# Attention block with LoRA, delta weights and residuals on one core: a new beginning, another order at the seam of two rounds, weight splits at other steps

## The chip, the cores and the metric

One core of a Trainium2 chip runs the whole program. The metric is the device time of one execution in microseconds (us), lower is better. The core's engines are PE (matmuls), DVE (elementwise), ACT (activation functions and copies), POOL (here the gather of the values and a few small operations) and SP (issues DMAs). Each works through its own instructions in order; they wait for each other by semaphores.

## What is computed

Four layers, each added to its input. The first is grouped-query attention with a paged cache and takes nearly all the time. Per batch (32 of them, 32 tokens, width 512):

```
q, k, v = x @ Wq.T, x @ Wk.T, x @ Wv.T          # 32 query heads, 8 key heads, D = 128
q, k = rope(rmsnorm(q) * wq, pos), rope(rmsnorm(k) * wk, pos)
k_all = concat(k_cache[block_table], k)         # 512 + 32 keys
v_all = concat(v_cache[block_table], v)
p = softmax(where(valid, q @ k_all.T * SCALE, -1e30))
x = x + (p @ v_all) @ Wo.T
x = x + x_chunks @ W[condition]                 # 16 conditions, 32 x 32
x = x + (x @ (weight + dW).T + bias + db)       # dW: sum of 32 scaled integer matrices
x = x + lora(x)                                 # rank 16
```

rope multiplies by cosines and sines of the positions; with the norm's weights folded in, they make four factors of 128 per token, called ropes below.

## The kernel before

The tokens are cut into 8 tiles of 128 (TILES; 4 batches of 32 each, BT = 4), the heads into 4 groups (GROUPS; 2 key heads and 8 query heads each). A round is one tile with one group: 32 rounds (ROUNDS), group by group. Within a round stand 8 pairs (PAIRS) of a batch and a key head; each is one score matmul against 512 + 32 keys, a mask and minimum (DVE, L771), an exponential (ACT, L537), five transposes of the probabilities (PE, L962), their copy out of PSUM (ACT, L531), and ten value matmuls (PE, L977). The round_ functions of PE, ACT and DVE run steps i = 0 to 9 over these: scores i, transposes i-1, values i-2. Everything else of a round is written into these steps by hand: the projection of the next tile (project, three parts, at steps 0, 2, 3), the output projection of the round before (24 matmuls at step 1, L1031 to L1033), the next tile's squares, rotation and norm, the sum of the delta weights (one 128x2048 operation at step 1, L793).

A 32-bit product of good accuracy is had from three matmuls with weights split into w_hi and w_lo. A group's weights come in pieces: a piece is cast by ACT (L439, L443) and the rest is subtracted by DVE (L629, L634). W_AT and WO_AT say at which step of which round a piece is split; the loads of 1 MB each go by SP through one buffer, stage, so a part can only be loaded when the pieces before it are split.

At the end of a round (step 8 and after) PE does: values 6, transposes 7, queries (transposes of the next tile's queries, L938 and L943), values 7, new_keys (L949, into PSUM bank MA, which the copy of the queries must have left), the next round's first scores, outputs (L1043, transposes of the second half of the outputs). ACT at the same place copies queries, new keys and outputs, issues four DMAs for the new values (load_values, L518), and comes to the next round's first exponential only then. DVE masks the first scores of the next round behind its outputs.

The beginning: SP issues eight small loads, the tokens, then three parts of the weights. DVE makes the row lists for the gather, all angles, and then the factors of all 8 tiles, into the buffer of the values (vv). POOL subtracts the first group's w_lo (L395), makes the roots of the norm (inverse_root, L380 and L383), then waits until the factors of all tiles are stored to DRAM (L316), and only then gathers the first values (gather, L404 and L410).

At the end POOL gathers the mix matrices (L423) behind the last values, and DVE's prepare_mixes (L865, step 3 of the last round) waits for them. SP's load_round holds a round's loads in this order: tokens, keys of batch 0, store of the stream, deltas, early weights, keys 1, stream, ropes, keys 2, late weights.

## Time and profile before

| what | value |
|---|---|
| median of 3 runs | 1415.41 us (1414.95 to 1418.87) |
| the profiled execution | 1416.6 us |
| its span, first to last instruction | 1414.8 us |
| PE busy | 1303.8 us, 92% |
| PE's weight loads | 1044.2 us, 74% |
| DVE busy | 784.8 us, 55% |
| POOL busy | 685.0 us, 48% |
| ACT busy | 640.9 us, 45% |
| DMA | 238.69 MB, mean 169 GB/s |

The profile is one execution, seen by the hardware profiler. The timeline lists instructions in order of time, with the start, the length, and in brackets how long the engine stood idle before it and what released it. Lengths of matmuls overlap, so distances from start to start tell more. SPq and ACTq are DMAs being issued by these engines. PE's granted clock, in the 40 slices of the page, is at 0.9 of the full 2.4 GHz or more except near the start, where it is 0.6 or 0.7 of it in parts.

### The profile page before, as it was taken

How to read it: one execution, taken by the hardware profiler on the slowest of the kernel's cores; microseconds unless marked ns; L12 is line 12 of the kernel's file. 1: busy time of each engine (PE TensorE's matmuls, PEld its weight loads, DVE VectorE, ACT ScalarE, POOL GpSimd, SP SyncE). 2: the span in 40 equal slices, each digit the busy share in tenths (PEclk: the TensorE clock that was granted, in tenths of full speed). 3: DMA queues.
4: the chain of work that ended last, by engine and by line, in shares of the span. 5: the costliest groups of instructions: out<-in, count | busy, mean ns of one | idle time of the engine just before them, and what ended most of it. 6: DMA issues, size and time to landing. Idle time of an engine off the chain costs nothing.

```text
span 1414.8 us, 31419 instructions
## 1 busy us (share of the span) xinstructions
PE 1303.8 (92%) x7602; PEld 1044.2 (74%) x7602; DVE 784.8 (55%) x1522; ACT 640.9 (45%) x1723; POOL 685.0 (48%) x721
## 2 busy tenths in 40 slices
PE   2599999999989999999999999999999999999698
PEld 1378787777768777777877777777877777777564
DVE  7565555556665555556665555556665555555322
ACT  2344544445454444445564444445554444444211
POOL 4374554455544545555443555554445455554300
PEclk9699999999999999999999999999999999999899
DMA  7766656678665656676765666566866666555311
GB/s 231 215 192 172 160 166 165 165 199 204 193 181 145 166 160 174 173 185 197 201 179 151 162 175 170 152 181 191 219 189 168 162 175 170 153 141 154 116 38 60
DMA packets 361485, 238.69 MB, mean 169 GB/s; under 512 B 309761, under 2 KB 314497, under 8 KB 356002
## 3 DMA queue, kind: packets, MB, share of 16 engines
q1 hardware_dynamic: 259202, 150.39, 37.2%
q0 software_dynamic: 24832, 67.27, 17.1%
q10 hardware_dynamic: 77376, 20.36, 6.7%
q14 instruction: 68, 0.56, 0.1%
q8 instruction: 7, 0.11, 0.0%
HBM read 221.05 MB, written 14.68 MB: 167 GB/s over the span
## 4 chain that ended last, share of the span: by engine, by line
PE 75%; issue 7%; ACTq 5%; DVE 4%; SPq 3%; ACT 2%; POOL 2%; DMA 1%; DVEq 0%; POOLq 0%
PE psum L977 19%; PE psum L992 13%; PE psum L962 9%; PE psum L1031 4%; PE psum L1032 4%; PE psum L1033 4%; PE psum L928 4%; PE psum L929 4%; PE psum L930 4%; ACTq L518 4%; PE psum L994 2%; PE psum L1076 2%; PE psum L1043 2%; SPq L225 2%; POOL vv_sb L410 1%
## 5 line engine op out<-in xcount | busy, mean ns | idle before, releaser
L410 POOL DMA_INDIRECT vv_sb<-v,rows_now_sb x512 | 565.6, 1105 | 228.3 <-issue 123.7
L771 DVE CUSTOM_DVE_ANT_0 sc_sb<-psum,mask_sb 128x544 f32<-128x544 f32 x256 | 184.8, 722 | 339.0 <-PE psum L994 303.3
L992 PE MATMUL psum<-kT_sb,qT_sb 128*128 128x512 f32 x512 | 268.7, 607 | 50.6 <-DVE bias_sb L771 26.6
L531 ACT COPY pT_sb<-psum 128x640 f32<-128x640 f32 x256 | 176.7, 690 | 288.0 <-PE psum L962 171.5
L977 PE MATMUL psum<-vv_sb,pT_sb 128*128 128x128 f32 x2048 | 280.0, 280 | 7.8 <-DMA vv_sb<-v,rows_now_sb 6.6
L977 PEld LDWEIGHTS psum<-vv_sb,pT_sb 128*128 128x128 f32 x2048 | 249.9, 193 | 19.9 <-ACT pT_sb L531 7.3
L537 ACT ACTIVATE probs_sb<-sc_sb,bias_sb 128x544 f32<-128x544 f32 x256 | 192.6, 752 | 121.2 <-DVE bias_sb L771 110.1
L962 PE MATMUL psum<-ident_sb,probs_sb 128*128 128x128 f32 x1280 | 191.6, 281 | 8.4 <-ACT probs_sb L537 8.2
L380 POOL TENSOR_SCALAR varr_sb<-ssq_sb 128x10 f32<-128x10 f32 x32 | 7.1, 223 | 379.6 <-ACT qrope_sb L481 379.6
L994 PEld LDWEIGHTS psum<-kT_new_sb,qT_sb 128*128 128x128 f32 x512 | 98.2, 192 | 124.1 <-issue 124.1
L928 PE MATMUL psum<-w_hi_sb,x_hi_sb 128*128 128x512 f32 x384 | 161.6, 421 | 26.8 <-POOL w_lo_sb L395 18.9
L962 PEld LDWEIGHTS psum<-ident_sb,probs_sb 128*128 128x128 f32 x1280 | 154.4, 154 | 11.6 <-ACT probs_sb L537 11.1
L929 PE MATMUL psum<-w_lo_sb,x_hi_sb 128*128 128x512 f32 x384 | 153.1, 399 | 0.0
L930 PE MATMUL psum<-w_hi_sb,x_lo_sb 128*128 128x512 f32 x384 | 152.2, 396 | 0.0
L992 PEld LDWEIGHTS psum<-kT_sb,qT_sb 128*128 128x128 f32 x512 | 86.8, 191 | 70.8 <-issue 30.3
L481 ACT ACTIVATE qrope_sb<-qraw_sb 128x128 f32<-128x128 f32 x320 | 95.0, 302 | 45.2 <-issue 36.7
L1031 PE MATMUL psum<-wo_hi_sb,oT_hi_sb 128*128 128x512 f32 x256 | 105.3, 411 | 1.4 <-DVE oT_lo_sb L837 1.4
L928 PEld LDWEIGHTS psum<-w_hi_sb,x_hi_sb 128*128 128x128 f32 x384 | 74.2, 193 | 41.0 <-POOL w_lo_sb L395 19.3
L1032 PE MATMUL psum<-wo_lo_sb,oT_hi_sb 128*128 128x512 f32 x256 | 102.2, 399 | 0.0
L1033 PE MATMUL psum<-wo_hi_sb,oT_lo_sb 128*128 128x512 f32 x256 | 102.2, 399 | 0.0
L977 PE MATMUL psum<-v_new_sb,pT_sb 128*128 128x128 f32 x512 | 99.3, 276 | 0.0
L930 PEld LDWEIGHTS psum<-w_hi_sb,x_lo_sb 128*128 128x128 f32 x384 | 73.8, 192 | 16.3
(116 smaller groups left out, 1705.9 us busy)
## 6 DMA issues: line engine op xcount, KB each, us to landing
kT_sb<-kT SPq DMA_DIRECT2D x1552, 32.0 KB
wq_in_sb<-wq SPq DMA_DIRECT2D x32, 1024.0 KB, 7.0
kT_sb<-kT ACTq DMA_DIRECT2D x496, 32.0 KB
stage_sb<-wqkv SPq DMA_DIRECT2D x10, 1024.0 KB, 6.1
x_in_sb<-xT SPq DMA_DIRECT2D x32, 256.0 KB
stage_sb<-wo SPq DMA_DIRECT2D x8, 1024.0 KB, 5.2
vv_sb<-v,rows_now_sb POOLq DMA_INDIRECT x512
acc_sb<-stream SPq DMA_DIRECT2D x32, 256.0 KB, 2.6
```

Source lines behind the costliest of these rows:

```text
L410: po.indirect_dma_start(out=vv[:, b, c, :], out_offset=None, in_=t["v"], in_offset=bass.IndirectOffsetOnAxis(ap=rows_now[:, b, c:c + 1], a ...
L531: nc.scalar.copy(pT[:, j % 2, :], psum[:, 512 * PT:512 * PT + PCOLS]).then_inc(s["pt_sb"], 1)
L537: nc.scalar.activation(probs[:, i % 2, 0:KEYS], sc[:, i % 2, :], ACT.Exp, bias=bias[:, i % 2:i % 2 + 1], scale=-1.0, accum_out=sums[:, i:i ...
L771: nc.vector.tensor_tensor_reduce(out=sc[:, i % 2, :], in0=psum[:, 512 * SC:512 * SC + KEYS], in1=mask[:, i // GH % 2, :], scale=-SCALE, sc ...
L928: mm(out, x_hi[:, k, :], w_hi[:, k, cs], start=(k == 0), stop=False)
L929: mm(out, x_hi[:, k, :], w_lo[:, k, cs], start=False, stop=False)
L930: ins = mm(out, x_lo[:, k, :], w_hi[:, k, cs], start=False, stop=(k == KC - 1))
L962: ins = nc.tensor.transpose(psum[:, 512 * PT + P * c:512 * PT + P * (c + 1)], probs[:, j % 2, P * c:P * (c + 1)], ident[:])
L977: ins = mm(bank(O)[:, D * (j % HALF):D * (j % HALF + 1)], pT[:, j % 2, P * c:P * (c + 1)], vals, start=(c == 0), stop=(c == CH))
L992: mm(bank(SC).rearrange("p (j k) -> p j k", j=NPP), qT[:, h, b, :], kT[:, b, :, PSIZE * h:PSIZE * (h + 1)], start=True, stop=True)
L1031: mm(bank(WO), o_hi, wo_hi[:, h, :], start=(h == 0), stop=False)
L1032: mm(bank(WO), o_hi, wo_lo[:, h, :], start=False, stop=False)
```

## The change

It has five parts.

- **Beginning.** SP issues tokens and weights first; the small loads go by ACT's queue. The factors of all tiles lie in wq_in and stage in place of vv, sines and cosines in o_nat and acc. DVE makes the angles' first half, the row lists, all three w_lo splits (POOL's before), the angles' second half, the factors of tile 0 alone before the first rotation, those of tile 1 (into rope) after the norm, and the others in step 0 of the first round (later_factors). POOL's gather of the first round starts when the row lists are made; inverse_root(1) stands behind it.
- **Seam.** PE: transposes 7, queries, new keys (into bank WO), values 6, the next round's first scores, values 7; then the next tile's projection, and outputs behind it. DVE: first mask before the outputs. ACT: first exponential before the new values' DMAs, and these before the copy of the outputs.
- **Weights at group changes.** Pieces at other steps, see W_AT, WO_AT; SEAM is the place behind step 9. A load of part 0 is written at the end of the round before; part 2 stands before the keys of batch 2.
- **First round.** Delta scales at step 2, sum of the delta weights at step 6, output pieces at step 5 and at the seam.
- **Last round.** POOL gathers the mixes before the last values; prepare_mixes at step 4, prepare_bias at step 5.

The core of the diff:

```diff
-W_AT = ({2: (0,), 3: (1,), 7: (2,), 8: (3,)}, {2: (4, 5)})
+W_AT = ({1: (0, 1), 3: (2, 3)}, {1: (4, 5)})
-WO_AT = {2: (0,), 3: (1,), 7: (2,), 8: (3,)}
+SEAM = PAIRS + 2
+WO_AT = {2: (0, 1), SEAM: (2, 3)}
+FIRST_WO_AT = {5: (0, 1), SEAM: (2, 3)}
...
-        ropes = vv[:].rearrange("p b c n -> p (b c n)").rearrange("p (t f d) -> p t f d", t=TILES, f=4)
+        ropes = [part.rearrange("p (t f d) -> p t f d", t=TILES // 2, f=4) for part in (wq_in[:].bitcast(F32), stage[:])]
+        sines = [o_nat[:].rearrange("p h d -> p (h d)"), acc[:]]
+        angle_in = sc[:, 1, :]
...
             sp.dma_start(x_in[:], t["xT"][0]).then_inc(s["xt_in"], 16)
-            sp.dma_start(pages[:], t["pages"]).then_inc(s["pages_in"], 16)
...
-            sp.wait_ge(s["w_lo_done"], 3 * HALVES)
-            load_keys(0, 0, 0, 2, True)
-            load_output_weights(0, 0)
-            sp.wait_ge(s["ropes_made"], 1)
-            sp.dma_start(t["ropes"], ropes.rearrange("p t f d -> p (t f d)")).then_inc(s["ropes_out"], 16)
-            load_keys(0, 0, 0, 3, True)
-            sp.wait_ge(s["ropes_out"], 16)
-            load_rope(1, 1)
-            load_deltas(0)
...
             sp.wait_ge(s["zeroed"], 2)
             load_values(0)
+            sp.wait_ge(s["w_lo_done"], 3 * HALVES)
+            for b in range(2, BT):
+                load_keys(0, 0, 0, b, True)
+            sp.wait_ge(s["ropes_made"], 3)
+            every = t["ropes"].rearrange("p (t n) -> p t n", t=TILES)
...
+            sp.wait_ge(s["ropes_out"], 16 * 4)
+            load_output_weights(0, 0)
+            load_deltas(0)
...
-                            for part in range(3):
-                                cs = slice(512 * part, 512 * (part + 1))
-                                po.wait_ge(s["w_hi_done"], (part + 1) * HALVES)
-                                po.tensor_tensor(w_lo[:, :, cs], w_stages[part], w_hi[:, :, cs].bitcast(F32),
-                                                 ALU.subtract).then_inc(s["w_lo_done"], HALVES)
-                            inverse_root(1)
-                            po.wait_ge(s["ropes_out"], 16)
-                            po.wait_ge(s["multiplied"], 3)
...
             gather(1, True)
+            inverse_root(1)
             inverse_root(2)
             with po.Fori(2, ROUNDS) as n:
                 gather(n)
                 inverse_root(n + 1)
-            gather(ROUNDS)
...
+            gather(ROUNDS)
...
                 if not last:
                     take_queries(n + 1)
                     take_new_keys(n + 1)
-                take_outputs(n, 1)
+                    exponentials(n + 1, 0)
+                for piece in output_weights.get(SEAM, ()):
+                    act.wait_ge(s["wo_parts"], new * (16 * WO_PARTS) + 16 * (piece // HALVES + 1))
+                    split_output_weights(piece)
                 if not last:
                     load_values(n + 1)
+                take_outputs(n, 1)
...
+            reduce_angles(0)
+            split_tokens(0)
+            page_rows_and_lengths()
+            split_first_weights(0)
+            split_first_weights(1)
+            v.wait_ge(s["angles"], 1)
+            reduce_angles(1)
+            split_first_weights(2)
...
             take_proj(0, True)
+            v.wait_ge(s["achain"], 2)
+            first_tile = ropes[0][:, 0:1]
+            chained(factors(first_tile, slice(0, 1), 0))
+            factors(first_tile, slice(0, 1), 1).then_inc(s["ropes_made"], 1)
...
             normalise(0)
             split_tokens(1)
+            second_factors()
             take_queries(0)
...
+                    if first and i == 0:
+                        later_factors(0)
+                        later_factors(1)
+                        v.wait_ge(s["ropes_made"], 3)
+                    if first and i == 2:
+                        delta_scales()
+                    if i == (6 if first else 1):
...
-                    if i == 3 and last:
+                    if i == 4 and last:
                         prepare_mixes()
...
                 if not last:
                     take_queries(n + 1)
+                    masked(n + 1, 0)
                 outputs(n, 1)
+                for piece in output_weights.get(SEAM, ()):
+                    v.wait_ge(s["wo_hi_done"], new * (WO_PARTS * HALVES) + (piece + 1))
+                    split_output_weights(piece)
                 low_outputs(n, 1)
...
-            def new_keys(n):
-                pe.wait_ge(s["qt_sb_a"], n + 1)
+            def new_keys(n, first=False):
+                if not first:
+                    pe.wait_ge(s["acc_done"], n - 1)
                 for h in range(GH):
-                    ins = nc.tensor.transpose(bank(MA)[:, P * h:P * (h + 1)], qrope[:, QH + h, :], ident[:])
+                    ins = nc.tensor.transpose(bank(WO)[:, P * h:P * (h + 1)], qrope[:, QH + h, :], ident[:])
...
-                    if i >= 2:
-                        values(n, i - 2)
                     if i == PAIRS:
-
                         transpose_probs(n, PAIRS - 1)
                         if not last:
                             queries(n + 1)
+                            new_keys(n + 1, first)
+                    if i == PAIRS + 1 and not last:
+                        scores(n + 1, 0)
+                    if i >= 2:
+                        values(n, i - 2)
...
+                    if i == 0 and not first:
+                        outputs(n - 1, 1)
...
-                if not last:
-                    new_keys(n + 1)
-                    scores(n + 1, 0)
-                outputs(n, 1, last)
+                if last:
+                    outputs(n, 1, True)
```

## Rows read from the trace of the kernel before

**Rows 1.** Timeline, 129 to 144 us, a seam: start us, length, engine, line, out<-in [idle <-releaser]
```profile
129.50 1.02 PE L992 MATMUL psum<-kT_sb,qT_sb 128*128 128x512 f32 x2
...
131.08 1.06 PE L977 MATMUL psum<-vv_sb,pT_sb 128*128 128x128 f32 x8
...
132.20 1.10 PE L977 MATMUL psum<-vv_sb,pT_sb 128*128 128x128 f32 x8
132.21 0.75 ACT L537 ACTIVATE probs_sb<-sc_sb,bias_sb 128x544 f32<-128x544 f32 x1 [0.18 <-DVE bias_sb L771]
...
133.36 0.71 PE L962 MATMUL psum<-ident_sb,probs_sb 128*128 128x128 f32 x5
...
137.14 1.12 PE L992 MATMUL psum<-kT_sb,qT_sb 128*128 128x512 f32 x2 [0.63 <-ACT kT_new_sb L492]
...
139.07 2.48 ACTq L518 DMA_DIRECT2D v_new_sb<-v_nat_sb  x4
...
143.08 0.76 PE L962 MATMUL psum<-ident_sb,probs_sb 128*128 128x128 f32 x5 [0.45 <-ACT probs_sb L537]
...
143.60 0.48 PE L1031 MATMUL psum<-wo_hi_sb,oT_hi_sb 128*128 128x512 f32 x1
```

**Rows 2.** Timeline, first and last output projection that starts inside a round
```profile
104.24 0.48 PE L1031 MATMUL psum<-wo_hi_sb,oT_hi_sb 128*128 128x512 f32 x1
...
1304.60 0.48 PE L1031 MATMUL psum<-wo_hi_sb,oT_hi_sb 128*128 128x512 f32 x1
```

**Rows 3.** Timeline, 0 to 84 us, the beginning
```profile
5.88 0.29 DVE L614 TENSOR_SCALAR pT_sb<-pT_sb,cols_sb 128x128 f32<-128x128 int32 x1 [5.88 <-DMA sc_sb<-k_norm_rep]
...
23.46 4.75 POOL L395 TENSOR_TENSOR w_lo_sb<-kT_sb,w_hi_sb 128x2048 fp32r<-128x2048 f32 x1
...
46.75 1.48 DVE L728 TENSOR_TENSOR qrope_sb<-rotated_sb,rstd_sb 128x1280 f32<-128x1280 f32 x1
...
51.25 2.07 PE L992 MATMUL psum<-kT_sb,qT_sb 128*128 128x512 f32 x2 [0.46 <-ACT kT_new_sb L492]
...
57.02 0.18 POOL L404 COPY rows_now_sb<-page_rows_sb 128x4 int32<-128x4 int32 x1 [10.56 <-DMA ropes<-vv_sb]
...
68.22 2.05 PE L977 MATMUL psum<-vv_sb,pT_sb 128*128 128x128 f32 x8 [6.59 <-DMA vv_sb<-v,rows_now_sb]
...
82.53 1.02 POOL L410 DMA_INDIRECT vv_sb<-v,rows_now_sb  x1 [0.30 <-issue]
```

**Rows 4.** Timeline, 1314 to 1329 us, the last round
```profile
1314.00 0.95 POOL L423 DMA_INDIRECT stage_sb<-mix,mix_rows_sb  x1 [0.30 <-issue]
...
1328.54 2.08 PE L992 MATMUL psum<-kT_sb,qT_sb 128*128 128x512 f32 x2 [10.01 <-DVE bias_sb L771]
```

**Rows 5.** Timeline, 315 to 322 and 424 us, round of a weight change and a loop's end
```profile
315.57 1.03 ACT L439 CAST w_hi_sb<-stage_sb 128x1024 fp32r<-128x1024 f32 x1
...
316.64 1.23 DVE L629 TENSOR_TENSOR w_lo_sb<-stage_sb,w_hi_sb 128x1024 fp32r<-128x1024 f32 x1 [1.85 <-ACT w_hi_sb L439]
...
320.50 0.72 DVE L771 CUSTOM_DVE_ANT_0 sc_sb<-psum,mask_sb 128x544 f32<-128x544 f32 x1
...
321.29 1.12 PE L992 MATMUL psum<-kT_sb,qT_sb 128*128 128x512 f32 x2 [1.15 <-DVE bias_sb L771]
...
424.67 1.93 PE L992 MATMUL psum<-kT_sb,qT_sb 128*128 128x512 f32 x2 [2.76 <-DVE bias_sb L771]
```

**Rows 6.** DMA issues by line: count, KB each, median us from issue to landing
```profile
wq_in_sb<-wq SPq DMA_DIRECT2D x32, 1024.0 KB, 7.0
...
stage_sb<-wqkv SPq DMA_DIRECT2D x10, 1024.0 KB, 6.1
```

**Rows 7.** Timeline, 143 to 145 us, a gather instruction beside the deltas' sum on DVE
```profile
143.47 2.35 DVE L793 SCALAR_TENSOR_TENSOR wT_sb<-wq_in_sb,dscale_sb,wT_sb 128x2048 f32<-128x2048 int32 x1
...
144.10 2.55 POOL L410 DMA_INDIRECT vv_sb<-v,rows_now_sb  x1 [0.30 <-issue]
```

More of the change, by code:

```diff
@@ L238, in load_rope, with load_round @@
                 sp.dma_start(rope[:].rearrange("p f d -> p (f d)"), t["ropes"][:, bass.ds(i * (4 * D), 4 * D)]).then_inc(s["rope_in"], 16)
-            def load_round(m, i, kg, ki, store=True, load=True, early=(), late=()):
+            def load_round(m, i, kg, ki, store=True, load=True, early=(), middle=(), late=()):
                 load_tokens(m, i)
@@ L254, in load_round @@
                 load_rope(m, i)
+                for load_part, g, part in middle:
+                    load_part(g, part)
                 for b in range(2, SP_B) if kg is not None else ():
@@ L335, in _ @@
+            with sp.Fori(1, GROUPS - 1) as g:
+                load_group(g)
+            load_group(GROUPS - 1, True)
             store_stream(ROUNDS - 3, ROUNDS - 3)
@@ L674, in _, with factors @@
-            last_factors.then_inc(s["ropes_made"], 1)
-            v.wait_ge(s["ropes_made"], 1)
+                nc.vector.tensor_scalar(r, r, PI_F, -PI_F, ALU.min, ALU.max).then_inc(s["angles"], 1)
+            sin_t, cos_t = (sines[kind].rearrange("p (t d) -> p t d", t=TILES) for kind in range(2))
+            def factors(out, tiles, kind):
+                nt = tiles.stop - tiles.start
+                sn, cs = sin_t[:, tiles], cos_t[:, tiles]
+                w1 = angle_in[:, D * (1 + kind):D * (1 + kind) + HD].unsqueeze(1).to_broadcast([P, nt, HD])
+                w2 = angle_in[:, D * (1 + kind) + HD:D * (2 + kind)].unsqueeze(1).to_broadcast([P, nt, HD])
+                chained(nc.vector.tensor_tensor(out[:, :, kind, 0:HD], cs, w1, ALU.mult))
+                chained(nc.vector.tensor_tensor(out[:, :, kind, HD:D], cs, w2, ALU.mult))
+                chained(nc.vector.scalar_tensor_tensor(out[:, :, 2 + kind, 0:HD], sn, -1.0, w2, ALU.mult, ALU.mult))
+                return nc.vector.tensor_tensor(out[:, :, 2 + kind, HD:D], sn, w1, ALU.mult)
@@ L876, in prepare_bias @@
                 nc.vector.tensor_copy(wb, bcol[0:B, 3:4].to_broadcast([B, P])).then_inc(s["wdone"], 1)
[L878 removed]
+            masked(0, 0)
+            round_(0, new=0, output_weights=FIRST_WO_AT, first=True)
             with v.Fori(0, GROUPS - 1) as g:
@@ L917, in _, with project @@
             mm = nc.tensor.matmul
-            def project(m, part):
+            def project(m, part, first=False):
                 pe.wait_ge(s["w_lo_done"], m // TILES * (3 * HALVES) + (part + 1) * HALVES)
@@ L923, in project @@
                     pe.wait_ge(s["x_lo_done"], m + 1)
+                    if not first:
+                        pe.wait_ge(s["qt_sb_a"], m)
                 elif part == 2:
```

206 lines of the change are left out of this document (108 added, 98 removed).

## The prediction, made before the changed kernel had run

> **What bounds the kernel.** The page first: PE 92% busy, so time is won only where PE stands. Then the timeline of a seam between rounds, then of the beginning, of a group change and of the last round, each read for PE's idle time and its releaser.
>
> Count from T, the start of the transposes of the eighth probabilities (133.36). [rows 1] show that values 6 stand before them (132.20), values 7 behind the queries; then PE waits 0.63 for the new keys' copy, and 0.45 for the first exponential (142.19), which stands on ACT behind the four v_new issues (139.07, 2.48 us). From T to the output projection (143.60) are 10.24 us; the work in it is 8.6 (transposes 0.55, queries 0.87, values 1.12, new keys 0.22, scores 1.0, outputs 0.44, projection 2.85, scores 1.0, transposes 0.55: start-to-start distances), so a seam wastes 1.6. One round is 143.60 - 104.24 = 39.36 us [rows 1, 2].
>
> The beginning: scores start at 51.25, but values only at 68.22, since the gather starts at 57.02, when the rotary factors have left its buffer [rows 3]. In the last round PE idles 10.01 us, as DVE waits for the mixes that POOL issues from 1314.00 [rows 4].
>
> The profiled execution took 1416.6 us (span 1414.8), 1.2 above the median; I sum against 1416.6.
>
> **Seam, 30 times.** Now the transposes of probabilities 7 come straight after values 5, queries, new keys (another bank, no wait for the queries' copy), values 6, scores, values 7 follow; the first mask and exponential stand before outputs, v_new issues and PSUM copy.
> - New wait: scores 7 start at 129.50, values 5 at 131.08 and end at 132.20, but exponential 7 starts at 132.21 and takes 0.75 [rows 1]. With 0.15 to reach PE the transposes start at 133.11. So T moves only 0.25 earlier, with 0.9 idle before it.
> - From new T on: 0.55+0.87+0.22+1.12 = 2.78 to the scores. The keys' copy: it started 0.42 behind the keys' transposes before, ACT's two copies ahead end at T+1.98, so it is ready at T+2.6, hidden by 0.2. Without that cover it costs the old 0.63.
> - Scores to T+3.8, values 7 to T+4.9, projection 0 to T+7.75, outputs to T+8.2, scores 1, transposes 0 to T+9.8. The output projection needs oT_lo: ACT's copy at T+8.4 (v_new issues run T+5.3 to 7.8, 2.48), DVE 0.7 by T+9.75, PE at T+9.95. Exponential 0 is long done. 9.95 against 10.24.
> Sum 0.25+0.29 = 0.54 a round; bounds 0 (hand-overs as slow as the old ones) and 1.6 (all of it). 30 rounds: -16.2.
>
> **Weights at group changes.** From 104.24 to 1304.60 are 1200.36 us for 30 rounds [rows 2]; 30 x 39.36 = 1180.8, so changes cost 19.6 now.
> - Pieces 2, 3 go to step 3 of the round before the last of a group. Measured from the first transposes of the round (300.2 there), pieces 0, 1 at step 1 are split at +10.2 (casts 1.03 each, splits 1.23 each [rows 5]); mask 2 and the stream addition come behind them, so SP's store, delta load and load of part 1 (queued in that order) go out at +13 to +14. A 1 MB load lands after 6.1, one beside the deltas 7 [rows 6]: +21. Then two casts and two splits end 3.5 later (1.07+1.23+1.23). DVE's rotary work until mask 4 was 320.50-317.87 = 2.63, and PE's scores 5 begin 0.79 behind that [rows 5]: +28. PE is ready at +20.3. Stall 7.8, where it was 1.15. DVE queue behind the waiting split: copy of projections, cross, multiply, add, mask 4; all PE work waits for that. The clock then is half for a while (in [rows 4] a pair of scores after 10 idle is 2.08 long, against 1.02 in [rows 1]): +2. So 10 x 3 = 30; bounds 3 x 1.7 (as now) and 3 x 12.
> - Pieces 4, 5 and first output pieces (steps 1, 2): DVE is behind by 2.5 us where it idled 3 to 5 waiting for scores: nothing; two output pieces at the seam, before v_new issues and copy: casts 2.1, DVE split 1.23 twice, copy at T+9.5, PE at T+11.0: 1.1 x 3 = 3.3.
> - At the loop's end DVE came back late, and PE waited 2.76 [rows 5], at a halved clock after it (1.93 for the pair). Now mask 0 precedes the branch and the output projection (5.6) covers mask 1; I leave 1.1 twice = 2.2; bounds 0 and 2 x 5.
> Together 35.5 against 19.6: +15.9.
>
> **Beginning.** Removed: POOL's three splits (4.75 each), the eight small factor operations on all tiles before the first scores, the wait for the 2 MB store. DVE starts at 5.88 and needs small loads only [rows 3]; now three of them on ACT's queue, so about 4.5. Before the gather's row list stand 12 angle operations, the token split and eight small ones: 8.0, so POOL starts at 12.5. The gather took 57.02 to 83.55 = 26.5 [rows 3]. A gather instruction beside a DVE operation of 2.35 took 2.55 [rows 7], otherwise 0.95: now DVE has three such splits and a dozen of 0.7 beside it: +3, so 42; then the roots, 3.2 (0.65, 2.33 and gaps), which stand on POOL behind the whole gather, release the normalisation (46.75 before): 45.5. DVE's own chain (splits 2.35 x3, second angles 4.5, first factors 2.2, rotation 5.8, masks 0.9) is done by 33.5, hidden. Token split, second tile's factors (2.1) and copy follow: the distance 46.75 to 51.25 grows from 4.5 to 5.2, scores 0 at 50.7, say 50. Bounds 44 (gather in its plain 23) and 58.
> First round: values have data. But 16 later factor operations (6.2) before mask 1, deltas' scales (2.2) before rotation: 2.7 idle; output weights and deltas are loaded only after the factors' store (three-step chain on SP: +9.7, 10 for the store, 6 to 8 to land), splits at step 5 delay outputs: 4.6 idle; deltas' sum (2.35) at step 6: 2 idle. That is T at +41.75, output projection at +52.75 with the seam splits: 50+52.75 = 102.75, against 104.24: -1.5 (bounds -8, +8).
>
> **Last round.** Mixes are issued before the last gather, which so starts 10 us later on POOL; each of its four parts would still land 1 to 3 us ahead of its values. -10.0 idle, -2.1 of half clock; mixes' work (2.5) at step 4 after a mask exceeds PE's step of 2.7 by 1.5: -10.6 (bounds -12, -7).
>
> Sum: -16.2+15.9-1.5-10.6 = -12.4; 1416.6-12.4 = 1404.2, at the median's level 1403.
>
> By the Trainium skill (SBUF — State Buffer, Who interferes with whom) a DVE instruction with two SBUF inputs and a GpSimd instruction that reads SBUF exclude each other, the later one fully blocked. The 2.55 beside 2.35 agrees. Taken in full it is rival B.
>
> **Rivals.**
> A. Part 1 of the weights lands in time, or DVE works through: stall 2 instead of 7.8 and no clock drop, and code loading hidden. For: the landing is one DMA time. 3 x 8 less: 1379; with half of it 1390. Chance 0.2.
> B. The first gather is blocked by all of DVE's two-input work between 12.5 and 33.5 (17 us): normalisation at 53, scores at 58, so 1403+8 = 1411. For: [rows 7]. Against: most are 0.7 long and leave gaps. The change then doesn't do what it says: no earlier scores. Chance 0.15.
> C. Slower: ACT's copy of the second outputs queues behind the v_new issues, these behind their wait for values 7, and each seam's output projection starts later than T+9.95. Beyond T+10.5 (0.55 x 30 = 16.5) the kernel is over 0.3% slower than before; at T+10.8, where the issues start only when values 7 and exponential 0 are both over, it is 1403 + 0.85 x 30 = 1428. For: copy and split have no cover on PE. Against: the issues took 2.48 and would have to start at T+6.2, not T+5.3. Chance 0.12.
> My forecast 0.53: 1392 to 1411.
>
> **Numbers.** 1403. Low 1378 takes in A, high 1420 takes in B and leaves out C. A measurement tells 0.3% (4.2 us) from nothing. Faster (below 1411.2): 0.49 of mine, 0.2 of A, 0.07 of B = 0.76. Same: 0.04+0.08 = 0.12. Slower 0.12.
>
> **To be seen afterwards.** Plain rounds 38.8 apart (output projection to output projection), with PE idle 0.9 before the transposes of probabilities 7 and released by ACT, none for the keys' copy. At the three group changes a wait of scores 5 for DVE of about 8. First scores near 50, no wait of values for the gather. No 10 us wait in the last round. Wrong if the pitch is 39.3 or 38.0, if the scores 5 wait is under 3, or if first scores start before 44 or after 58.

## The result, and the profile after

The changed kernel took 1399.36 us (median of 4 runs, 1396.44 to 1400.25) against 1416.17 of the kernel before in the same session: ratio 0.9875, 95% interval 0.9854 to 0.9897. The forecast was 1403. The profiled execution took 1398.6, span 1396.8, at a mean clock of 0.979.

Three stretches, cut at the first and the last output projection that starts inside a round, show where the 18.0 us between the two spans are:

| stretch | before [rows 2] | after | difference | predicted |
|---|---|---|---|---|
| start to first output projection | 104.24 | 100.28 | -4.0 | -1.5 |
| 30 rounds between | 1200.36 | 1196.35 | -4.0 | -0.3 |
| last round and tail | 110.20 | 100.17 | -10.0 | -10.6 |

Timeline of the changed kernel, 100 us on, a seam (start us, length, engine, line, out<-in, count [idle <-releaser]); L1022 are the transposes of probabilities, L1037 values, L997 queries, L1009 new keys, L1052 scores, L1093 the output projection:
```profile
100.28 0.49 PE L1093 MATMUL psum<-wo_hi_sb,oT_hi_sb 128*128 128x512 f32 x1 [0.35 <-DVE oT_lo_sb L893]
...
129.16 0.76 PE L1022 MATMUL psum<-ident_sb,probs_sb 128*128 128x128 f32 x5 [0.74 <-ACT probs_sb L536]
...
130.63 0.38 PE L1009 MATMUL psum<-ident_sb,qrope_sb 128*128 128x128 f32 x2
...
131.08 0.39 ACT L500 COPY kT_new_sb<-psum 128x256 f32<-128x256 f32 x1
...
131.97 1.02 PE L1052 MATMUL psum<-kT_sb,qT_sb 128*128 128x512 f32 x2
...
134.10 0.76 ACT L536 ACTIVATE probs_sb<-sc_sb,bias_sb 128x544 f32<-128x544 f32 x1 [2.63 <-DVE bias_sb L814]
...
134.43 0.55 ACTq L526 DMA_DIRECT2D v_new_sb<-v_nat_sb  x1
...
135.01 1.90 ACTq L526 DMA_DIRECT2D v_new_sb<-v_nat_sb  x3
```
This answers to [rows 1]. The waits of 0.63 (keys' copy) and 0.45 (exponential 0) are gone; one of 0.74 for exponential 7 stands ahead of T = 129.16. Scores 0 (131.97) find the keys' copy done at 131.47. The output projection starts at 139.05, T+9.89. Between output projections plain rounds take 38.77 to 38.83. Before, the first of them took 39.36, but the later ones less: the median of the 18 plain rounds was 39.28, so a round gained 0.50.

The round in which the weights' pieces 0 to 3 are split, 300 us on (L433 casts, L632 splits, L259 load of a part of the weights, L291 deltas' load, L275 store of the stream):
```profile
301.69 2.36 DVE L632 TENSOR_TENSOR w_lo_sb<-stage_sb,w_hi_sb 128x1024 fp32r<-128x1024 f32 x2 [4.73 <-ACT w_hi_sb L433]
...
305.80 0.35 SPq L275 DMA_DIRECT2D stream<-acc_sb  x1
306.50 0.34 SPq L291 DMA_DIRECT2D wq_in_sb<-wq  x1
...
307.20 0.61 SPq L259 DMA_DIRECT2D stage_sb<-wqkv  x1
...
315.19 1.99 ACT L433 CAST w_hi_sb<-stage_sb 128x1024 fp32r<-128x1024 f32 x2 [5.12 <-DMA stage_sb<-wqkv]
...
316.26 2.36 DVE L632 TENSOR_TENSOR w_lo_sb<-stage_sb,w_hi_sb 128x1024 fp32r<-128x1024 f32 x2 [8.78 <-ACT w_hi_sb L433]
...
322.04 2.08 PE L1052 MATMUL psum<-kT_sb,qT_sb 128*128 128x512 f32 x2 [8.36 <-DVE bias_sb L814]
```
This answers to [rows 5], where the wait was 1.15. The load of part 1 of the weights goes out at 307.20 and its data are cast at 315.19, 8.0 later. DVE has idled 8.78 when it begins the splits of pieces 2 and 3, and PE 8.36 when its scores start. At the two other changes PE's wait is 8.37 and 8.20. These rounds take 48.79, 50.03 and 49.16, together 31.6 over three plain ones of 38.78. Windows over the same round show the clock (columns: busy time and instruction count of each engine, granted clock, DMA share):
```profile
core 0: us, PE busy (x) PEld busy (x) DVE busy (x) ACT busy (x) POOL busy (x), PEclk, DMA share, GB/s
...
320.00:326.00 6.00, 3.96 (x16) 2.92 (x17) 4.98 (x13) 3.01 (x12) 2.17 (x2) 0.56 0.03 11
326.00:333.00 7.00, 6.38 (x47) 5.23 (x46) 6.14 (x13) 4.96 (x11) 3.64 (x6) 1.00 0.76 233
```
After the 8.36 of idle PE's granted clock is 0.50, the level of 1.2 GHz, from 322 to 325, and 1.00, the level of 2.4 GHz, from 326 on (the first line is a mean of both levels). The pair of scores takes 2.08 instead of 1.02.

The beginning, and the last round, against [rows 3] and [rows 4] (L403 the gather of values, L657 a split of the first weights, L388 the roots, L770 the normalisation):
```profile
7.02 0.17 DVE L661 CAST small_sb<-small_sb 128x8 f32<-128x8 int32 x1 [7.02 <-DMA sc_sb<-c_inv_freq]
...
14.81 0.18 POOL L397 COPY rows_now_sb<-page_rows_sb 128x4 int32<-128x4 int32 x1 [12.05 <-DVE lens_sb L651]
...
23.61 2.29 DVE L657 TENSOR_TENSOR w_lo_sb<-kT_sb,w_hi_sb 128x2048 fp32r<-128x2048 f32 x1
...
24.09 2.66 POOL L403 DMA_INDIRECT vv_sb<-v,rows_now_sb  x1 [0.81 <-POOL rows_now_sb L397]
...
41.61 0.94 POOL L403 DMA_INDIRECT vv_sb<-v,rows_now_sb  x1 [0.30 <-issue]
...
43.09 1.99 POOL L388 TENSOR_TENSOR rstd_sb<-varr_sb,cols_sb 128x10 f32<-128x10 f32 x1 [0.18 <-POOL varr_sb L385]
45.11 1.49 DVE L770 TENSOR_TENSOR qrope_sb<-rotated_sb,rstd_sb 128x1280 f32<-128x1280 f32 x1 [9.93 <-POOL rstd_sb L388]
...
49.98 2.04 PE L1052 MATMUL psum<-kT_sb,qT_sb 128*128 128x512 f32 x2 [0.91 <-ACT kT_new_sb L500]
...
83.13 2.08 PE L1037 MATMUL psum<-vv_sb,pT_sb 128*128 128x128 f32 x8 [4.47 <-DVE o_nat_sb L904]
...
1312.14 2.08 PE L1037 MATMUL psum<-vv_sb,pT_sb 128*128 128x128 f32 x8 [2.42 <-DMA vv_sb<-v,rows_now_sb]
```
First scores at 49.98 (51.25 before) and no wait of values for the gather at 68 any more; DVE stands 9.93 us idle before the normalisation, since the roots come on POOL behind the gather. In the last round the wait of 10.01 is gone and one of 2.42 for the second of the gather's four parts (values 2) has come.

### The profile page after: what moved, and what is told of

Same layout as the page of the kernel before. It is cut to its first block, busy times and chain, and to the rows that moved or that the text cites. A ratio compares the mean times of both kernels' runs of the same rounds, so it can differ in the third digit from the quotient of the medians.

```text
span 1396.8 us, 31362 instructions
## 1 busy us (share of the span) xinstructions
PE 1290.3 (92%) x7602; PEld 1039.1 (74%) x7602; DVE 782.4 (56%) x1542; ACT 636.3 (46%) x1723; POOL 673.1 (48%) x718
## 4 chain that ended last, share of the span: by engine, by line
PE 76%; issue 6%; DVE 5%; ACT 5%; POOL 3%; DMA 3%; ACTq 2%; SPq 0%; DVEq 0%; POOLq 0%
PE psum L1037 17%; PE psum L1052 13%; PE psum L1022 9%; PE psum L987 6%; PE psum L988 6%; PE psum L989 5%; PE psum L1093 4%; PE psum L1095 3%; PE psum L1094 3%; ACT probs_sb L536 2%; DVE sc_sb L814 2%; PE psum L1054 2%; POOL vv_sb L403 2%; PE psum L1138 2%; PE psum L1105 2%
## 5 line engine op out<-in xcount | busy, mean ns | idle before, releaser
L403 POOL DMA_INDIRECT vv_sb<-v,rows_now_sb x512 | 563.6, 1101 | 228.3 <-issue 123.8
L1052 PE MATMUL psum<-kT_sb,qT_sb 128*128 128x512 f32 x512 | 266.6, 603 | 28.1 <-DVE bias_sb L814 27.2
L1037 PE MATMUL psum<-vv_sb,pT_sb 128*128 128x128 f32 x2048 | 279.2, 280 | 6.9 <-DVE o_nat_sb L904 4.5
L1037 PEld LDWEIGHTS psum<-vv_sb,pT_sb 128*128 128x128 f32 x2048 | 252.0, 194 | 11.4 <-DVE o_nat_sb L904 7.6
L1022 PE MATMUL psum<-ident_sb,probs_sb 128*128 128x128 f32 x1280 | 192.5, 282 | 25.3 <-ACT probs_sb L536 25.3
L1022 PEld LDWEIGHTS psum<-ident_sb,probs_sb 128*128 128x128 f32 x1280 | 155.3, 156 | 31.7 <-ACT probs_sb L536 31.7
L1052 PEld LDWEIGHTS psum<-kT_sb,qT_sb 128*128 128x128 f32 x512 | 85.8, 193 | 36.9 <-DVE bias_sb L814 25.5
L1093 PE MATMUL psum<-wo_hi_sb,oT_hi_sb 128*128 128x512 f32 x256 | 104.4, 408 | 2.6 <-DVE oT_lo_sb L893 2.6
L1037 PE MATMUL psum<-v_new_sb,pT_sb 128*128 128x128 f32 x512 | 99.7, 277 | 0.0
L893 DVE TENSOR_TENSOR oT_lo_sb<-psum,oT_hi_sb 128x512 fp32r<-128x512 f32 x64 | 44.1, 688 | 83.3 <-ACT oT_hi_sb L587 55.8
```

The lines of the kernel that those rows point to most:

```text
L403: po.indirect_dma_start(out=vv[:, b, c, :], out_offset=None, in_=t["v"], in_offset=bass.IndirectOffsetOnAxis(ap=rows_now[:, b, c:c + 1], a ...
L1022: ins = nc.tensor.transpose(psum[:, 512 * PT + P * c:512 * PT + P * (c + 1)], probs[:, j % 2, P * c:P * (c + 1)], ident[:])
L1037: ins = mm(bank(O)[:, D * (j % HALF):D * (j % HALF + 1)], pT[:, j % 2, P * c:P * (c + 1)], vals, start=(c == 0), stop=(c == CH))
L1052: mm(bank(SC).rearrange("p (j k) -> p j k", j=NPP), qT[:, h, b, :], kT[:, b, :, PSIZE * h:PSIZE * (h + 1)], start=True, stop=True)
L1093: mm(bank(WO), o_hi, wo_hi[:, h, :], start=(h == 0), stop=False)
```

## The experiments

All are the changed kernel with one edit, except e1, e7, e10 and e11; each was timed beside the kernel before, and the ratios are to that one. "Pitch" is the distance of two output projections in plain rounds, 38.78 in the changed kernel.

**e1: the weights' pieces, and the load of part 2, back to late places.**
```diff
-W_AT = ({1: (0, 1), 3: (2, 3)}, {1: (4, 5)})
+W_AT = ({1: (0, 1), 7: (2,), 8: (3,)}, {2: (4, 5)})
...
-                load_round(g * TILES, 0, g - 1, TILES - 1, early=((load_weights, g, 1),), middle=((load_weights, g, 2),))
+                load_round(g * TILES, 0, g - 1, TILES - 1, early=((load_weights, g, 1),), late=((load_weights, g, 2),))
```


> Undoes the new places of the weights' pieces: pieces 2, 3 at steps 7 and 8 of a group's last round but one, pieces 4, 5 at step 2 of its last round, part 2 of the weights loaded behind the keys. Theory (the landing of part 1 is waited for by DVE and then by PE): the three waits of scores 5 for DVE, 8.36, 8.37 and 8.20 us, go; the three group rounds, 10.0, 11.2 and 10.4 us over the plain pitch of 38.78 now, are then within 1 to 2.5 us of it. Sum -24 to -29, about 1373. Rival (the pieces cost the same wherever they stand, since DVE is late at step 8 too and delays the first mask of the next round): 3 to 4 us left in each, -18 to -21, about 1380. Second rival (the stall is not the weights'): no change, 1399.

1376.38 us, ratio 0.9712 (0.9695 to 0.9728). No wait of scores 5. The group rounds take 41.12, 41.10 and 41.12 and the ones behind them 39.1: 2.35 and 0.3 over the pitch, 7.9 in all against 31.6. Timeline of e1, the largest that is left:
```profile
329.69 1.12 PE L1052 MATMUL psum<-kT_sb,qT_sb 128*128 128x512 f32 x2 [1.72 <-DVE qT_sb L776]
```
Here DVE is late at the seam by the split of piece 3 ahead of its copy of the queries. So the early places cost the changed kernel 23 us in all. The edit moves pieces 4 and 5 and the load of part 2 too, but the three waits that went stood behind the splits of pieces 2 and 3, and the round with pieces 4 and 5 became 0.3 longer, not shorter.

**e2: part 1 of the weights loaded first.**
```diff
+                for load_part, g, part in first:
+                    load_part(g, part)
                 if store:
                     store_stream(m - 3, i + (TILES - 3))
                 load_deltas(m - 1)
...
-                load_round(g * TILES, 0, g - 1, TILES - 1, early=((load_weights, g, 1),), middle=((load_weights, g, 2),))
+                load_round(g * TILES, 0, g - 1, TILES - 1, first=((load_weights, g, 1),), middle=((load_weights, g, 2),))
```


> One change in SP's queue: in the round in which pieces 0 to 3 are split, the load of part 1 of the weights is issued ahead of the stream's store and the deltas' load, not behind them (it was issued at 307.20, the splits of pieces 0, 1 end at 304.05, the stream addition at about 305.7). Theory (part 1 lands 8 us after its issue and everything follows from that): the load goes out about 3 us earlier, the three waits fall from 8.4 to about 5.3, -9 to -10 in all, about 1390; if it also lands in 7 instead of 8, as no other 1 MB load is ahead of it, 4.4 and -12. Rival (the stall is DVE's own work in order, not the landing): waits stay at 8.4, 1399.

1385.80 us, ratio 0.9781 (0.9761 to 0.9802). Timeline of e2, the same round (some 1.8 us later in the span, by its beginning):
```profile
303.35 2.36 DVE L634 TENSOR_TENSOR w_lo_sb<-stage_sb,w_hi_sb 128x1024 fp32r<-128x1024 f32 x2 [4.59 <-ACT w_hi_sb L435]
305.97 0.61 SPq L261 DMA_DIRECT2D stage_sb<-wqkv  x1
...
308.16 0.34 SPq L293 DMA_DIRECT2D wq_in_sb<-wq  x1
...
312.02 2.00 ACT L435 CAST w_hi_sb<-stage_sb 128x1024 fp32r<-128x1024 f32 x2 [0.21 <-DMA stage_sb<-wqkv]
...
318.88 2.07 PE L1054 MATMUL psum<-kT_sb,qT_sb 128*128 128x512 f32 x2 [3.40 <-DVE bias_sb L816]
```
From the splits' start to the load's issue it is 2.6 us instead of 5.5, and from the issue to the cast 6.0 instead of 8.0, since no other load of 1 MB left 0.7 ahead of it. The waits are 3.40, 4.51 and 3.17. So the landing does set the stall. The 2.0 us by which it came sooner go with the deltas' load, which no longer stood ahead of it. By the Trainium skill (DMA: Bandwidth & Descriptors, Issuing engines are not separate DMA queues) all transfers run on the same 16 DMA engines and interleave. The 2.0 us agree. The third wait, 3.17, was not followed by a slow pair (1.13; the granted clock stayed at 1.00), the other two were (2.07 and 2.08; granted clock 0.50): their rounds are 6.5 and 7.0 over the pitch, the third 3.6. Beyond the wait itself these two lost 3.1 and 2.5, the third 0.4: by this difference the clock cost 2.1 and 2.7 us.

**e3: the roots in the middle of the first gather.**
```diff
                 for b in range(BT):
+                    if first and b == 2:
+                        inverse_root(1)
...
             gather(1, True)
-            inverse_root(1)
```


> Only POOL's order at the beginning: the roots for the first tile come between the second and third of the four parts of the first gather, not behind the gather. Theory (the first scores wait for the gather's instructions alone, by way of the roots that stand behind them on POOL; DVE idled 9.93 before the normalisation at 45.11): normalisation at about 35.5, first scores at about 40.3 instead of 49.98, the third and fourth part of the gather 3 us later but still before their values, and the whole 9 to 10 us shorter, about 1390. Rival (the first round is bound by the factors' store and the loads behind it on SP and takes the gain back at its fifth step, where output weights and deltas land): first scores at 40 but the first output projection only 2 to 4 us earlier than 100.28, about 1396.

1391.89 us, ratio 0.9824 (0.9808 to 0.9840). Timeline of e3:
```profile
32.61 2.39 POOL L388 TENSOR_TENSOR rstd_sb<-varr_sb,cols_sb 128x10 f32<-128x10 f32 x1 [0.18 <-POOL varr_sb L385]
...
36.01 1.49 DVE L771 TENSOR_TENSOR qrope_sb<-rotated_sb,rstd_sb 128x1280 f32<-128x1280 f32 x1
...
40.88 2.04 PE L1053 MATMUL psum<-kT_sb,qT_sb 128*128 128x512 f32 x2 [0.92 <-ACT kT_new_sb L501]
```
First scores are 9.1 earlier, the first output projection 7.6 (92.65). The first round lost 1.5 of it: a wait of 2.98 instead of 2.28 for DVE's later factors, and slower pairs. The theory holds for the first scores: in the changed kernel they hang on POOL's order, gather before roots. Of its 9 to 10 us 7.5 reached the total.

**e4: the new keys' bank undone.**
```diff
-                if not first:
-                    pe.wait_ge(s["acc_done"], n - 1)
+                pe.wait_ge(s["qt_sb_a"], n + 1)
                 for h in range(GH):
-                    ins = nc.tensor.transpose(bank(WO)[:, P * h:P * (h + 1)], qrope[:, QH + h, :], ident[:])
+                    ins = nc.tensor.transpose(bank(MA)[:, P * h:P * (h + 1)], qrope[:, QH + h, :], ident[:])
```


> Undoes the new bank alone: the new keys are turned into the bank of the first four heads' queries again, so their transposes wait for ACT's copy of these; the order on PE stays (transposes of probabilities 7, queries, new keys, values 6, scores). Theory (the copy of the queries stands behind that of probabilities 7 on ACT and ran 130.60 to 131.19, the keys' transposes started at 130.63): PE waits 0.6 to 0.75 before the new keys in each of 31 seams, pitch 38.78 -> 39.4, +19 to +23, about 1420, slower than the kernel before. Rival (a wait there is taken out of another one, as the seam's end hangs on DVE and ACT, not on PE): pitch up by less than 0.2, 1399 to 1405; then the bank bought nothing.

1422.81 us, ratio 1.0039 (1.0025 to 1.0053), pitch 39.46. Timeline of e4:
```profile
130.51 0.60 PE L1002 MATMUL psum<-ident_sb,qrope_sb 128*128 128x128 f32 x4
130.92 0.59 ACT L495 COPY qT_sb<-psum 128x512 f32<-128x512 f32 x1
...
131.56 0.44 PE L1008 MATMUL psum<-ident_sb,qrope_sb 128*128 128x128 f32 x2 [0.45 <-ACT qT_sb L495]
```
From the second queries to the keys' transposes it is 1.05 instead of 0.44. The whole rest follows, 0.68 in each round. Without the new bank the whole change would have been slower than the kernel before (1422.81 against 1417.34), and the seam too: 39.46 against 39.28. The bank carries more than the seam's gain.

**e5: values 6 ahead of the last transposes, values 7 ahead of scores 0.**
```diff
                     if i == PAIRS:
+                        values(n, PAIRS - 2)
                         transpose_probs(n, PAIRS - 1)
...
+                    if i == PAIRS + 1:
+                        values(n, PAIRS - 1)
                     if i == PAIRS + 1 and not last:
                         scores(n + 1, 0)
```


> Only PE's order at the seam: values 6 go back ahead of the transposes of probabilities 7, and values 7 stand ahead of the next round's scores 0. Theory (the 0.74 idle before the transposes is the price of putting them straight behind values 5, and the seam's end hangs on ACT's copy of the outputs behind the four v_new issues with only 0.2 of cover): the 0.74 wait goes, PE reaches the output projection 0.75 earlier, but oT_lo comes only about 0.4 earlier, since exponential 0 and the issues behind it start when they did; a wait of 0.3 to 0.5 for DVE's oT_lo appears before the output projection. Pitch 38.78 -> 38.4, -10 to -13, about 1387. Rival (the end of the seam has room): pitch 38.05, no new wait, -22, about 1377. Rival (exponential 7 was hidden by nothing else and another wait takes its place in full): pitch 38.8, 1399.

1386.84 us, ratio 0.9785 (0.9769 to 0.9801), pitch 38.2. The wait of 0.74 is gone, and one for oT_lo has come. Timeline of e5:
```profile
140.56 0.49 PE L1096 MATMUL psum<-wo_hi_sb,oT_hi_sb 128*128 128x512 f32 x1 [0.31 <-DVE oT_lo_sb L893]
```
The pitch gives 17 us, more than the theory's 12, and the total is 12.5 lower; 0.8 us is lost in each of the seams with output pieces (38.98).

**e6: exponential 0 behind the v_new issues.**
```diff
                     take_new_keys(n + 1)
-                    exponentials(n + 1, 0)
...
                     load_values(n + 1)
+                    exponentials(n + 1, 0)
                 take_outputs(n, 1)
```


> Only ACT's order at the seam: exponential 0 of the next round stands behind the four v_new issues instead of ahead of them, PSUM copy of the outputs last as before. Theory (issues wait for values 7 and run 134.43 to 136.91, then exponential 0 until about 137.95, copy of the outputs 137.95 to 138.6 instead of from 137.56, oT_lo done at 139.3 against an output projection at 139.05): +0.3 to +0.5 in each seam, a wait for DVE's oT_lo before the output projection, pitch 39.2, +10 to +14, about 1411. Rival (the issues don't hold up the engine, its work goes on beside them): pitch unchanged, 1399.

1411.37 us, ratio 0.9961 (0.9946 to 0.9976), pitch 39.03. Timeline of e6:
```profile
136.49 2.49 ACTq L526 DMA_DIRECT2D v_new_sb<-v_nat_sb  x4
...
139.15 0.75 ACT L536 ACTIVATE probs_sb<-sc_sb,bias_sb 128x544 f32<-128x544 f32 x1 [5.64 <-issue]
...
141.36 0.49 PE L1093 MATMUL psum<-wo_hi_sb,oT_hi_sb 128*128 128x512 f32 x1 [0.22 <-DVE oT_lo_sb L893]
```
The exponential stands behind the issues in ACT's program, and started only when they were over: they hold up what is queued behind them, and the rival fell. From T (131.19) to the output projection are 10.17. The pitch explains 7.5 of the 12 us; the rest is in the group rounds (50.40, 50.83 and 49.73, each with 39.35 behind it) and the beginning.

**e7: e5, and the issues ahead of exponential 0, the outputs' scaling ahead of mask 0.**
```diff
                     take_new_keys(n + 1)
+                    load_values(n + 1)
                     exponentials(n + 1, 0)
...
                     take_queries(n + 1)
-                    masked(n + 1, 0)
                 outputs(n, 1)
+                if not last:
+                    masked(n + 1, 0)
```


> The order of e5 and two exchanges more: on ACT the v_new issues go ahead of exponential 0, on DVE the outputs' scaling ahead of the next round's first mask. Values 7 now end before the next scores 0, so the issues start at values 7's end, about 2 us ahead of where exponential 0 lets them start. Theory: they are over before the outputs are turned, ACT's copy follows the transposes at once, no wait before the output projection. Pitch 38.78 -> 38.0, -22 to -26, about 1375. Rival (exponential 0 is now late for the transposes of probabilities 0): a wait of 0.3 to 0.7 there for ACT, pitch 38.4 to 38.7, 1387 to 1397.

1387.30 us, ratio 0.9787 (0.9771 to 0.9804). The pitch is 37.89, as the theory has it (-26.7 for 30 rounds), but the total is no better than e5's and 12 us above the theory's 1375. Timeline of e7, a plain seam's output projection and that of a seam with output pieces:
```profile
139.47 0.49 PE L1096 MATMUL psum<-wo_hi_sb,oT_hi_sb 128*128 128x512 f32 x1
...
418.38 0.49 PE L1096 MATMUL psum<-wo_hi_sb,oT_hi_sb 128*128 128x512 f32 x1 [1.85 <-DVE oT_lo_sb L893]
```
Half went back where the changed kernel had cover: three seams with output pieces cost 1.9 each (the first seam waits 2.71), the group rounds are 11.7, 12.9 and 11.8 over the pitch instead of 31.6 in all, and the last round is 2.8 longer.

**e8: the mixes in POOL's gap.**
```diff
-            with po.Fori(2, ROUNDS) as n:
+            with po.Fori(2, ROUNDS - 1) as n:
                 gather(n)
                 inverse_root(n + 1)
+            gather(ROUNDS - 1)
             po.wait_ge(s["wo_lo_done"], WO_PARTS * HALVES * GROUPS)
...
+            inverse_root(ROUNDS)
             gather(ROUNDS)
```


> Only POOL's order at the end: the eight mixes' gathers (11.1 us of POOL, 1282.18 to 1293.3) go into the 11.4 us in which POOL waited for ACT's squares before the last roots (1268.2 to 1279.6), and no longer ahead of the last gather of values. Theory (the last gather starts 11 us earlier, so its fourth part lands before values 6): the wait of 2.42 for it at 1312.14 goes, and with it the half clock behind it (a pair of 2.08), -3 to -4.5, about 1395. Rival (the mixes don't fit the gap and make the last roots late): a wait of the queries' transposes for DVE of 1 to 2 in the last seam takes it back, 1398.

1399.28 us, ratio 0.9869 (0.9852 to 0.9885): no gain in the total. In the trace the wait for the gather is gone, and from the last but one to the last output projection it is 30.05 instead of 33.20. The beginning, which the edit doesn't touch, took 2.1 longer in this execution (the last section shows the clock there), and the group rounds 1.3. So the 3 us are seen in their place, but not in the median; whether the other runs lost them as this one did isn't shown.

**e9: in the first round, outputs ahead of the output pieces' splits.**
```diff
+                    if first and i == 5:
+                        outputs(n, 0)
                     for piece in weights.get(i, ()):
...
-                    if i == 5:
+                    if i == 5 and not first:
                         outputs(n, 0)
```


> Only DVE's order in the first round: at step 5 the outputs' scaling goes ahead of the splits of output pieces 0 and 1, not behind them. Theory (the 4.47 idle of values 4 at 83.13, and the half clock behind it, are the price of these splits, which stand ahead of the scaling while values 3 were over at 78.66): the wait falls to 0 to 1.5, -3.5 to -5, about 1395. Rival (DVE is late as a whole in this round, by the splits and the deltas' sum behind them): the wait moves to the masks of scores 6 and 7 and the first output projection stays at 100.3, 1399.

1399.94 us, ratio 0.9880 (0.9864 to 0.9897): no gain, as the rival had it. Timeline of e9:
```profile
83.62 2.08 PE L1054 MATMUL psum<-kT_sb,qT_sb 128*128 128x512 f32 x2 [2.75 <-DVE bias_sb L814]
...
89.91 0.77 PE L1024 MATMUL psum<-ident_sb,probs_sb 128*128 128x128 f32 x5 [1.82 <-ACT probs_sb L536]
```
The 4.47 of values 4 became 2.75 before scores 6 and 1.82 before the last transposes. In the first round it is DVE's work as a whole that is late; its order alone doesn't help.

**e10: e2's load order, pieces 2 and 3 at steps 6 and 7.**
```diff
-W_AT = ({1: (0, 1), 3: (2, 3)}, {1: (4, 5)})
+W_AT = ({1: (0, 1), 6: (2,), 7: (3,)}, {2: (4, 5)})
...
-                load_round(g * TILES, 0, g - 1, TILES - 1, early=((load_weights, g, 1),), middle=((load_weights, g, 2),))
+                load_round(g * TILES, 0, g - 1, TILES - 1, first=((load_weights, g, 1),), late=((load_weights, g, 2),))
```


> The load order of e2 (part 1 of the weights ahead of stream store and deltas), pieces 2 and 3 at steps 6 and 7, part 2 loaded behind the keys, pieces 4 and 5 at step 2 of the next round. Part 1 lands at about step 4.5 of the round (312.0 in e2, against first transposes at about 294), so at step 6 nobody waits for it, and no piece stands at step 8, where e1 still had 2.35 in that round (a wait of 1.72 for DVE's copy of the queries). Theory (only landing and seam price the pieces): group rounds within 1 of the plain pitch, against 10.0 to 11.2 over it now, -28 to -31, about 1370. Rival (DVE, where normalisation and token split stand at step 6 too, is late for the seam wherever the pieces are): 2 to 3 left in each, about 1376, as e1.

1379.63 us, ratio 0.9730 (0.9714 to 0.9746): no better than e1. The group rounds take 42.73, 42.00 and 42.79. Timeline of e10:
```profile
322.42 1.23 DVE L634 TENSOR_TENSOR w_lo_sb<-stage_sb,w_hi_sb 128x1024 fp32r<-128x1024 f32 x1 [1.43 <-ACT w_hi_sb L435]
...
325.57 0.72 DVE L816 CUSTOM_DVE_ANT_0 sc_sb<-psum,mask_sb 128x544 f32<-128x544 f32 x1
...
327.23 1.33 PE L1024 MATMUL psum<-ident_sb,probs_sb 128*128 128x128 f32 x5 [2.72 <-ACT probs_sb L538]
```
Nobody waits for the landing any more. Now the split of the piece at step 6 (322.42) stands on DVE ahead of the normalisation, the token split and mask 7, which starts at 325.57 (323.34 in e1's trace, whose round runs 0.2 earlier), and exponential 7 and PE wait for it. The expectation was wrong that only landing and seam price a piece.

**e12: the mixes last, as before.**
```diff
+            gather(ROUNDS)
             po.wait_ge(s["wo_lo_done"], WO_PARTS * HALVES * GROUPS)
...
-            gather(ROUNDS)
```


> Undoes POOL's new order at the end alone: the eight mixes' gathers stand behind the last gather of values again. Theory (DVE in order waits for the mixes at step 4 of the last round): the last gather ends at about 1306.5, the mixes are issued until 1317.6 and landed at 1319; DVE, free at 1310.2, idles 8 to 9, and a wait of scores for DVE of 8 to 9 appears; the wait of 2.42 for the gather goes, half clock follows the idle. The distance from the last but one to the last output projection grows from 33.2 by 6 to 8, total about 1406. Rival (the cause of the 10.0 in the kernel before was the late last gather as a whole, not the place of the mixes): no such wait, 1396 to 1399.

1407.85 us, ratio 0.9947 (0.9930 to 0.9963). Timeline of e12:
```profile
1322.18 2.05 PE L1053 MATMUL psum<-kT_sb,qT_sb 128*128 128x512 f32 x2 [8.98 <-DVE bias_sb L815]
```
The distance of the last two output projections grows from 33.20 to 39.80. The wait for the mixes is back with 8.98, and the gather's 2.42 is gone. The new place of the mixes is worth 8.5 us, near the theory's 7.

**e11: together, what helped, and e8 and e9, which had shown no gain in the median.** The edits of e3, e7, e8, e9 and e10, and
```diff
-WO_AT = {2: (0, 1), SEAM: (2, 3)}
+WO_AT = {2: (0, 1), 7: (2,), SEAM: (3,)}
```


> All that helped in one kernel: roots in the middle of the first gather, outputs ahead of the splits in the first round, e7's order at the seam, e10's places and loads of the weights, mixes in POOL's gap, and of the output pieces 2 and 3 the first at step 7 and only the last at the seam. Theory (they act at different places and add): plain pitch 37.9 (-0.88 x 30 = -26), group changes -27, beginning -9 and -3, last round -3, minus 1 to 2 at each of four seams with an output piece, whose cover is gone in e7's order: about 1336, 1330 to 1345. Rival (time won on PE is waited for elsewhere: half clock, DVE and the loads, which are at work during the whole round, now come last): half of the sum is lost, about 1365.

1344.97 us (1343.06 to 1348.40), ratio 0.9483 (0.9467 to 0.9499) to the kernel before: it beats both kernels, the changed one by 54 us. The theory's sum was 1336, its range ended at 1345. The trace shows less than forecast at the group rounds (8.9 over the pitch in all, where 4.6 would be left) and at the beginning (first output projection at 93.03, where 88 would be). The page of e11:
```profile
PE 1287.8 (96%) x7602; PEld 1040.2 (77%) x7602; DVE 782.9 (58%) x1542; ACT 635.4 (47%) x1723; POOL 684.4 (51%) x718
...
PE 88%; DVE 5%; issue 3%; ACTq 2%; ACT 1%; DMA 1%; DVEq 0%
```
PE is busy for 96% of the span, 92% in the kernel before. The pitch is 37.89, the group rounds 40.84 to 40.90, the seams with output pieces 38.7.

## Why the prediction was right, and where not

The time was 3.6 us below the forecast and inside its range; the main mechanisms were those named. Of the terms the seam was forecast too large and the group changes and the beginning too dear: -15.0, +11.0, -4.0 and -10.0 were measured, against -16.2, +15.9, -1.5 and -10.6.

- **T and the seam.** T+9.95 was forecast, T+9.89 measured; idle before T 0.9, measured 0.74; keys' copy hidden by 0.2, measured 0.5 (131.47 against 131.97); pitch 38.82, measured 38.78. The term -16.2 took 39.36, the first plain round, for all of them; with the median, 39.28, the gain is 0.50 x 30 = 15.0. So group changes and loop ends cost the kernel before 22.0, not 19.6. e4 shows that the bank is needed for it (0.68 in each round), e6 that the exponential's place is (0.25).
- **Rival C** was close: ACT's copy came at T+8.4 as forecast. e6 put it 0.3 later and PE waited 0.22 in each round at T+10.17.
- **Group changes.** A stall of 7.8 and 2 of half clock were forecast, three waits of 8.20 to 8.37 and 1.6 to 2.9 beyond them measured: 31.6 against 30. The chain (issue at +13 to 14, landing at +21) was right: 307.20 and 315.19 are +13.7 and +21.6 from the first transposes of the round at 293.54. e1 and e2 show that the landing is the cause. Rival A (it lands in time) fell. What the single sums hide is where the change won at the same time. In the kernel before the rounds with the output pieces took 45.97, 45.77 and 41.59, in the changed kernel 38.77 each: 15.5 us over its pitch have gone. Timeline of the kernel before, the output projections at both ends of the first of them:
```profile
381.66 0.48 PE L1031 MATMUL psum<-wo_hi_sb,oT_hi_sb 128*128 128x512 f32 x1
...
427.63 0.77 PE L1031 MATMUL psum<-wo_hi_sb,oT_hi_sb 128*128 128x512 f32 x1
```
In this round PE waited for DVE 1.61, 1.22 and 2.76 us (the last at 424.67, [rows 5]). Whether the new places of the output pieces or the new order at the seam removed them, no run separates. The group rounds themselves went from 6.3 over the pitch to 31.6.
- **First step that failed: the output pieces at the seam.** "DVE split 1.23 twice, copy at T+9.5, PE at T+11.0: 1.1 x 3 = 3.3". The term was 3.3, measured was 0: the three rounds with such a seam (381.78 to 420.55, 704.68 to 743.45 and 1026.31 to 1065.08) take 38.77 each. The prediction put the casts before the issues in one queue, but the issues ran beside them (v_new from 1060.46 to 1062.9, casts from 1060.88 to 1062.9), and ACT's copy came no later (1063.59, T+8.4). Timeline of the changed kernel, such a seam:
```profile
1060.46 0.53 ACTq L526 DMA_DIRECT2D v_new_sb<-v_nat_sb  x1
...
1060.88 1.03 ACT L437 CAST wo_hi_sb<-stage_sb 128x1024 fp32r<-128x1024 f32 x1
...
1064.22 0.68 DVE L893 TENSOR_TENSOR oT_lo_sb<-psum,oT_hi_sb 128x512 fp32r<-128x512 f32 x1
```
DVE's splits fitted ahead of oT_lo, which was done at 1064.90, 0.18 before the output projection (1065.08). The cover is thin: e5's seams with output pieces are 0.8 longer than its plain ones, e7's 1.9.
- **Loop ends:** 2.2 forecast, 2.4 measured (40.20 and 39.79). So the whole term of the group changes, +15.9 in the forecast, was 33.0 - 22.0 = +11.0.
- **Second step, the beginning:** -1.5 forecast, -4.0 measured. DVE started at 7.02, not at 4.5, and POOL at 14.81, not at 12.5; the gather lasted 27.7 instead of 29.5, so that first scores came at 49.98, where 50 was forecast: two misses that cancelled, so the 50 came out by luck. From the first scores to the first output projection it was 50.30, where 52.75 was forecast: "deltas' sum at step 6: 2 idle" was not seen (before the last transposes stood 0.81, as elsewhere), and the seam with output pieces cost 0.35 instead of 1.1. The idles of 2.7 and 4.6 were 2.28 and 4.47.
- **Rival B** (the gather blocked in full) fell. Of 16 gather instructions, 0.95 alone, three were lengthened to 1.82 to 2.66, beside DVE's three splits of 2.3. They ended 0.85 to 0.99 behind the split beside them (24.09 + 2.66 against 23.61 + 2.29), which is about their own length: these were blocked until the split was over. By the Trainium skill (SBUF — State Buffer, Who interferes with whom), of a DVE instruction with two SBUF inputs and a GpSimd instruction that reads SBUF the later one is fully blocked. The three agree. Beside DVE's shorter operations none took more than 1.29, so 17 us of blocking never came together: the whole gather took 27.7, against 26.5 in [rows 3].
- **Last round.** -10.6 forecast, -10.0 measured, by two sizes that were off: "each of its four parts would still land 1 to 3 us ahead of its values", but the second came 2.42 late, with slow values behind it (2.08 for eight matmuls); and the mixes' work, put at +1.5, lay inside that wait. e12 prices the exchange in the changed kernel at 8.5.

## What to carry to other kernels

Before splitting a load in several parts through one buffer, write the chain from the last reader to the next cast (split, issue, landing, cast, split) and put each part a landing apart, and the load ahead of other large ones in its queue: here the early places cost 23 us. Judge an edit of many parts by undoing each: the bank and the mixes carried this one, the early pieces took more than the whole change gained (23 against 17 us), and the roots' order left 7.5 lying. And take a plain round's time as the median of many: the first one alone was 0.08 too long, 2.4 us in 30 rounds. When PE gets faster at a seam, the covers of everything beside it shrink: e7 won 26.7 in plain rounds and kept 12.

## What was unexpected of the hardware

- In e2 a wait of 3.17 us was followed by a pair of scores of 1.13 us at a granted clock of 1.00, waits of 3.40 and 4.51 by pairs of 2.07 and 2.08 at 0.50. A stall can so cost its wait alone, or 2 to 3 us more.
- The stretch up to the first output projection, the same in these six kernels, took 100.28 and 100.22 in the profiled executions of the changed kernel and of e12, but 101.82 to 102.40 in those of e1, e2, e8 and e10. The clock is most of it. PE waits for DVE before the scores at about 60.6; behind that wait, from 60 to 65 us, the granted clock was 1.00 in the changed kernel and e12 (waits of 2.28 and 2.22), but 0.66 to 0.71 in the four others (waits of 2.57 to 3.04). From these scores to the values behind the wait of 4.47 it was 22.6 us in the first two, 24.2 in the four. One profile can so move a stretch by 2 us, two thirds of what e8 was to show.
